# Scores, hop sums and elu kept in their PSUM banks, work moved from VectorE to ScalarE, and a new order of the work

## The diff under test

Layer 0: the row logit and the slope of the scores (Prelu with the row logit as bias) are made by ScalarE, in the scores' PSUM bank; exp works there too, and VectorE's first product with adj reads the bank. The sum of the hops and the bias is written back to its bank, and x1 is formed from there. Layer 1: the row logits and the slope are made by ScalarE in the bank, and VectorE's capping reads it. Elu: ScalarE makes relu(-h) and exp of its negative; VectorE's positive part is written back to the bank, and x2 is made from it. Third norm: VectorE computes -mean * rstd (norm_shift), ScalarE applies scale, shift and relu in one pass per graph. The two loads that ScalarE issued are issued by SyncE, whose list is the only one; the lists of all engines and the table of banks are ordered anew. The arithmetic of TensorE is the same, except that two of the warming matmuls near the start are dropped.

```diff
+        shift = sb("shift", [P, 2, G])
...
-        STEPS = {"att0": 3, "att1_cols": 3, "c0": 3, "bias_rows": 3, "leaky0": 2, "trans": 4, "masked1": 2, "parts": 2, "att1": 2, "norm0": 3, "norm1": 3, "norm2": 3, "norm3": 3,
...
+        STEPS = {"att0": 3, "att1_cols": 3, "c0": 3, "bias_rows": 3, "trans": 4, "att1": 2, "norm0": 3, "norm1": 3, "norm2": 3, "norm3": 3,
...
+            load_x(1)
+            load_columns()
+            load_wv_t()
+            load_weight("k2")
+            load_weight("k0")
+            load_weight("k1")
+            load_x(2)
...
+            def f_row_logit(n):
+                if n == 1:
+                    act.wait_ge(*upto("c0", 1))
+                again(act, "leaky0", n, 1)
+                act.wait_ge(*upto("sup2", n))
+                act.activation(row_logit[:, :], sup2[:, :, D], ACT.Identity, bias=c0[:, 0:1]).then_inc(sem["row_logit"], 1)
+
             def f_exp0(n):
+                scores = bank("COL_LOGITS0", n)[:, 0:G * N]
+                act.wait_ge(*upto("row_logit", n))
+                act.wait_ge(*upto("COL_LOGITS0", n))
+                for g in range(G):
+                    last = act.activation(scores[:, g * N:(g + 1) * N], scores[:, g * N:(g + 1) * N], ACT.Prelu,
+                                          bias=row_logit[:, g:g + 1], alpha=SLOPE)
+                last.then_inc(sem["leaky0"], 1)
                 act.wait_ge(*upto("leaky0", n))
-                act.activation(edge0[:, :, :], edge0[:, :, :], ACT.Exp).then_inc(sem["exp0"], 1)
+                act.activation(scores, scores, ACT.Exp).then_inc(sem["exp0"], 1)
 
...
+            def f_logits1(n):
+                act.wait_ge(*upto("COL_LOGITS1", n))
+                for g in range(G):
+                    scores = bank("COL_LOGITS1", n)[:, g * N:(g + 1) * N]
+                    last = act.activation(scores, scores, ACT.Prelu, bias=wh_logits[:, g, 0:1], alpha=SLOPE)
+                last.then_inc(sem["logits1"], 1)
...
+            def f_neg(n):
+                again(act, "x2", n, 1)
+                act.wait_ge(*upto("H_PRIME", n))
+                act.activation(neg_part[:, :, :], bank("H_PRIME", n).rearrange("p (g d) -> p g d", g=G), ACT.Relu, scale=-1.0)\
+                    .then_inc(sem["neg"], 1)
+
             def f_elu(n):
-                act.wait_ge(sem["parts"], 2 * n - 1)
-                act.activation(neg_part[:, :, :], neg_part[:, :, :], ACT.Exp).then_inc(sem["exp_neg"], 1)
+                act.wait_ge(*upto("neg", n))
...
+            def f_apply2(n):
+
+                again(act, "ZT", n, 1)
+                act.wait_ge(*upto("shift", n))
+                for g in range(G):
+                    act.activation(hn2[:, g, :], x2[:, g, :], ACT.Relu, bias=shift[:, n % 2, g:g + 1],
+                                   scale=rstd[2][n % 2][:, g:g + 1]).then_inc(sem["hn2"], 1)
...
-            act.dma_start(cols[:, :], att_cols).then_inc(sem["att_in"], 16)
-            act.dma_start(wv_t[:, :, :], by_chunk(l0_wv_t)).then_inc(sem["att_in"], 16)
...
+            def norm_shift(k, n):
+                dve.wait_ge(*upto(f"rstd{k}", n))
+                for g in range(G):
+                    last = dve.tensor_scalar(shift[:, n % 2, g:g + 1], mv[k][n % 2][:, g, 0:1], rstd[k][n % 2][:, g:g + 1], -1.0,
+                                             ALU.mult, ALU.mult)
+                last.then_inc(sem["shift"], 1)
...
-            def f_row_logit(n):
-                dve.wait_ge(*upto("c0", 1))
-                dve.wait_ge(*upto("sup2", n))
-                dve.tensor_scalar(row_logit[:, :], sup2[:, :, D], c0[:, 0:1], None, ALU.add).then_inc(sem["row_logit"], 1)
-
-            def f_logits0(n):
+            def f_transition(n):
                 again(dve, "TRANS_T", n, 1)
-                dve.wait_ge(*upto("COL_LOGITS0", n))
-                dve.wait_ge(*upto("row_logit", n))
-                for g in range(G):
-                    z = dve.tensor_scalar(edge0[:, g, :], bank("COL_LOGITS0", n)[:, g * N:(g + 1) * N], row_logit[:, g:g + 1], None, ALU.add)
-                z.then_inc(sem["leaky0"], 1)
-
-            def f_leaky0(n):
-                dve.wait_ge(sem["leaky0"], 2 * n - 1)
-                dve.scalar_tensor_tensor(edge0[:, :, :], edge0[:, :, :], SLOPE, edge0[:, :, :], ALU.mult, ALU.max)\
-                    .then_inc(sem["leaky0"], 1)
-
-            def f_transition(n):
                 dve.wait_ge(*upto("exp0", n))
                 dve.wait_ge(*adj_in(n))
                 for g in range(G):
-                    a = dve.tensor_tensor_reduce(out=edge0[:, g, :], in0=edge0[:, g, :], in1=adj_ij[n % 2][:, g, :], scale=1.0,
+                    a = dve.tensor_tensor_reduce(out=edge0[:, g, :], in0=bank("COL_LOGITS0", n)[:, g * N:(g + 1) * N], in1=adj_ij[n % 2][:, g, :], scale=1.0,
                                                  scalar=0.0, op0=ALU.mult, op1=ALU.add, accum_out=row_sum[:, g:g + 1])
...
             def f_hops(n):
-                dve.wait_ge(*upto("bias_rows", 1))
+                if n == 1:
+                    dve.wait_ge(*upto("bias_rows", 1))
+                dve.wait_ge(*upto("AGG0", n))
+                summed = bank("AGG0", n).rearrange("p (g d) -> p g d", g=G)
+                dve.tensor_tensor(summed, summed, per_graph(bsum), ALU.add).then_inc(sem["hops"], 1)
+
+            def f_x1(n):
                 again(dve, "parts", n, 3)
-                dve.wait_ge(*upto("AGG0", n))
-                dve.tensor_tensor(x1(n)[:, :, :], bank("AGG0", n).rearrange("p (g d) -> p g d", g=G), per_graph(bsum), ALU.add)\
-                    .then_inc(sem["hops"], 1)
-
-            def f_x1(n):
                 dve.wait_ge(*upto("hops", n))
-                dve.scalar_tensor_tensor(x1(n)[:, :, :], x1(n)[:, :, :], 0.0, x0(n)[:, :, :], ALU.max, ALU.add)\
-                    .then_inc(sem["x1"], 1)
+                dve.scalar_tensor_tensor(x1(n)[:, :, :], bank("AGG0", n).rearrange("p (g d) -> p g d", g=G), 0.0, x0(n)[:, :, :],
+                                         ALU.max, ALU.add).then_inc(sem["x1"], 1)
 
...
-            def f_logits1(n):
+            def f_maxima1(n):
                 again(dve, "H_PRIME", n, 1)
-                dve.wait_ge(*upto("COL_LOGITS1", n))
-                for g in range(G):
-                    z = dve.tensor_scalar(edge1[:, g, :], bank("COL_LOGITS1", n)[:, g * N:(g + 1) * N], wh_logits[:, g, 0:1], None, ALU.add)
-                z.then_inc(sem["logits1"], 1)
-
-            def f_maxima1(n):
+                dve.wait_ge(*upto("cap", n))
                 dve.wait_ge(*upto("logits1", n))
-                dve.scalar_tensor_tensor(edge1[:, :, :], edge1[:, :, :], SLOPE, edge1[:, :, :], ALU.mult, ALU.max)\
-                    .then_inc(sem["masked1"], 1)
-                dve.wait_ge(sem["masked1"], 2 * n - 1)
-                dve.wait_ge(*upto("cap", n))
-                dve.scalar_tensor_tensor(edge1[:, :, :], cap[:, :, :], NEG_INF, edge1[:, :, :], ALU.add, ALU.min)\
-                    .then_inc(sem["masked1"], 1)
-                dve.wait_ge(sem["masked1"], 2 * n)
+                scores = bank("COL_LOGITS1", n)[:, 0:G * N].rearrange("p (g n) -> p g n", g=G)
+                dve.scalar_tensor_tensor(edge1[:, :, :], cap[:, :, :], NEG_INF, scores, ALU.add, ALU.min).then_inc(sem["masked1"], 1)
+                dve.wait_ge(*upto("masked1", n))
                 dve.tensor_reduce(neg_max1[:, :], edge1[:, :, :], AX.X, ALU.max, negate=True).then_inc(sem["neg_max1"], 1)
 
...
-            def f_neg(n):
-                again(dve, "x2", n, 1)
-                dve.wait_ge(*upto("H_PRIME", n))
-                dve.tensor_scalar(neg_part[:, :, :], bank("H_PRIME", n).rearrange("p (g d) -> p g d", g=G), 0.0, None, ALU.min)\
-                    .then_inc(sem["parts"], 1)
-
             def f_pos(n):
+                dve.wait_ge(*upto("neg", n))
+                both = bank("H_PRIME", n).rearrange("p (g d) -> p g d", g=G)
+                dve.scalar_tensor_tensor(both, both, 0.0, x1(n)[:, :, :], ALU.max, ALU.add).then_inc(sem["parts"], 1)
+
+            def f_x2(n):
                 again(dve, "x2_biased", n, 1)
                 again(dve, "hn2", n, 1)
-                dve.scalar_tensor_tensor(x2[:, :, :], bank("H_PRIME", n).rearrange("p (g d) -> p g d", g=G), 0.0, x1(n)[:, :, :],
-                                         ALU.max, ALU.add).then_inc(sem["parts"], 1)
-
-            def f_x2(n):
                 dve.wait_ge(*upto("parts", n))
                 dve.wait_ge(*upto("exp_neg", n))
-                dve.scalar_tensor_tensor(x2[:, :, :], neg_part[:, :, :], -1.0, x2[:, :, :], ALU.add, ALU.add)\
-                    .then_inc(sem["x2"], 1)
+                dve.scalar_tensor_tensor(x2[:, :, :], neg_part[:, :, :], -1.0, bank("H_PRIME", n).rearrange("p (g d) -> p g d", g=G),
+                                         ALU.add, ALU.add).then_inc(sem["x2"], 1)
 
             def f_stats2(n):
                 dve.wait_ge(*upto("x2", n))
                 norm_stats(2, x2, n)
-
```

(315 more changed lines are left out.)

1236 lines of the change are left out of this document (526 added, 710 removed), and 54 rows, old and new, of the table BANK.

## The program it belongs to

```python
h = relu(layernorm(x)); x = x + L0(h, adj)            # graphs of 128 nodes, 256 features
#   Xw = h @ Wv + bv; e = leaky_relu(sj + si + ab, 0.2); a = adj * exp(e)
#   T = a / (rowsum(a) + 1e-12);  H = sum_k (T^k h) @ Wk[k] + bk[k], k = 0..2;  relu(H)
h = relu(layernorm(x)); x = x + L1(h, adj)
#   Wh = h @ W; e = leaky_relu(Wh1 + Wh2.T, 0.2); att = softmax(where(adj > 0.5, e, -9e15)) over rows
#   elu(att @ Wh)
h = relu(layernorm(x)); x = x + L2(h, adj)            # three GCN layers: adj @ (x @ W) + b, relu after two
h = relu(layernorm(x)); x = x + L3(h, nodemask, adj)  # 8 heads of 64: softmax(q k^T / 8) * 0.33
#   + 0.33 * adjacency + 0.33 * exp(-distance), times v, then W_out and b_out
```

## Where the time went without the edit

| | value |
|---|---|
| time, median of 3 | 333.68 us |
| the profiled execution | 333.67 us, span of its slowest core (6) 331.9 us |
| spans and granted clocks of cores 0 to 7 | 324.8 / 325.2 / 330.4 / 331.5 / 331.6 / 325.4 / 331.9 / 325.2 us; 0.989 / 0.983 / 0.964 / 0.959 / 0.959 / 1.000 / 0.959 / 0.984 |
| busy on core 6 | TensorE 311.3 us (94%), weight load 281.9 (85%), VectorE 251.1 (76%), ScalarE 170.5 (51%), GpSimd 118.8 (36%) |
| TensorE busy on core 5, by stage | 75 to 100 us: 24.02; 100 to 150: 48.24; 150 to 200: 49.01; 200 to 250: 48.41; 250 to 300: 49.48 |
| VectorE busy on core 5 in the same stages | 23.01; 45.16; 41.31; 38.28; 28.79 |
| other VectorE groups that the change takes away (core 6, busy us for all 8 pairs) | row logit 2.5 (313 ns each); row logits added to the scores 4.8 in layer 0 and 4.8 in layer 1 (343 ns each); slope of layer 1 3.3 (418 ns); relu after the third norm 3.4 (421 ns) |
| shortest VectorE operations on 128 x 2 | 192 ns for one (eps added to the variance) |

### Profiler output for the unedited kernel

The page is one execution under the profiler, slowest core; times in us unless marked ns, Lnnn a source line. Parts: engine busy times, 40 slices in busy tenths (PEclk is TensorE's granted clock), DMA queues, the critical chain, the costliest instruction groups (busy, mean ns, idle before and its releaser), DMA issues. The chain is left out here.

```text
span 331.9 us, 7150 instructions; the slowest of 8 cores (324.8 to 331.9 us)
## 1 busy us (share of the span) xinstructions
PE 311.3 (94%) x2475; PEld 281.9 (85%) x2475; DVE 251.1 (76%) x719; ACT 170.5 (51%) x566; POOL 118.8 (36%) x134
## 2 busy tenths in 40 slices
PE   8997877799999999999999899899999999999996
PEld 3796767688998889889998799799999798898985
DVE  1579687989998999869998848987776446854663
ACT  2343341445634946239348454657653579217671
POOL 2487561302241721126404312436103247321351
PEclk9589585999999999999999999999999999999999
DMA  6845410010100100000000001100001000110001
GB/s 155 271 88 160 137 34 16 1 42 10 32 32 19 33 18 2 1 32 2 18 0 4 0 6 44 34 2 18 2 0 34 0 3 1 34 34 2 1 2 63
DMA packets 12828, 11.47 MB, mean 35 GB/s; under 512 B 885, under 2 KB 11898, under 8 KB 12794
## 3 DMA queue, kind: packets, MB, share of 16 engines
q1 hardware_dynamic: 12378, 10.76, 10.8%
q10 hardware_dynamic: 416, 0.27, 0.4%
HBM read 8.93 MB, written 2.10 MB: 33 GB/s over the span
## 5 line engine op out<-in xcount | busy, mean ns | idle before, releaser
L356 POOL TENSOR_TENSOR rstd<-veps,expo 128x2 f32<-128x2 f32 x32 | 23.3, 728 | 85.6 <-DVE veps L903 85.3
L646 ACT ACTIVATE area_a<-ps,row_max 128x128 f32<-128x128 f32 x128 | 45.6, 416 | 5.6 <-DVE row_max L1130 5.6
L385 POOL TENSOR_TENSOR area_a<-area_a,inv_exps 128x512 f32<-128x512 f32 x32 | 33.0, 1043 | 22.2 <-DVE inv_exps L1135 22.2
L646 ACT ACTIVATION_READ_ACCUMULATOR area_a<-ps,row_max 128x1 f32 x128 | 32.8, 257 | 0.0
L908 DVE TENSOR_SCALAR hn<-x,mv,rstd 128x256 f32<-128x256 f32 x64 | 30.5, 520 | 2.6 <-POOL rstd L356 2.3
L1555 PE MATMUL ps<-k_hi,h_lo 128*128 128x256 f32 (+1 forms) x96 | 27.4, 332 | 3.5 <-DVE h_lo L912 3.5
L1555 PE MATMUL ps<-k_lo,h_hi 128*128 128x256 f32 (+1 forms) x96 | 29.3, 315 | 1.1 <-DVE edge L970 0.9
L895 DVE BATCH_NORM_STATS2 stats<-x 128x6 f32<-128x256 f32 x64 | 23.8, 413 | 6.7 <-DMA x<-x 6.6
L1555 PE MATMUL ps<-k_hi,h_hi 128*128 128x256 f32 (+1 forms) x96 | 28.4, 305 | 0.0
L1130 DVE TENSOR_REDUCE row_max<-ps 128x4 f32<-128x512 f32 x32 | 21.3, 680 | 8.5 <-PE ps L1555 8.4
L1555 PEld LDWEIGHTS ps<-k_lo,h_hi 128*128 128x128 f32 x96 | 20.6, 215 | 2.7 <-issue 1.4
(11 more groups left out here) (175 smaller groups left out, 965.4 us busy)
## 6 DMA issues: line engine op xcount, KB each, us to landing
x<-x SPq DMA_DIRECT2D x8, 256.0 KB, 2.8
out_x<-x SPq DMA_DIRECT2D x8, 256.0 KB, 2.1
area_a<-l_wqkv SPq DMA_DIRECT2D x3, 512.0 KB, 5.1
adj_ij<-adj SPq DMA_DIRECT2D x8, 128.0 KB, 2.2
adj_ji<-adj_t SPq DMA_DIRECT2D x8, 128.0 KB, 2.2
area_b<-l_wk SPq DMA_DIRECT2D x3, 256.0 KB, 6.4
area_c<-l_w SPq DMA_DIRECT2D x2, 256.0 KB, 5.4
area_c<-l_wout SPq DMA_DIRECT2D x1, 512.0 KB, 4.0
```

Of the source, the lines that this page charges most:

```text
L356: gp.tensor_tensor(rstd[k][n % 2][:, :], veps[k][n % 2][:, :], expo[:, :], ALU.pow).then_inc(sem[f"rstd{k}"], 1)
L385: gp.tensor_tensor(half(exps, q), half(exps, q), half(inv_exps, q).unsqueeze(2).broadcast_to([P, HALF, N]), ALU.mult)\
L646: e = act.activation(half(exps, q)[:, i, :], bank(f"dots{q}", n)[:, i * N:(i + 1) * N], ACT.Exp, bias=half(row_max, q)[:, i:i + 1], accum_ ...
```

## Forecast, written ahead of the run

TensorE was taken to bound the kernel, the gain being its idle time: 6 us between 30 and 75 us, 1 up to 150 and perhaps 1 at the start, so 333.7 - 8 = 325.7 us, range 319 to 331.

## On the chip

Faster: a run takes 4.6% less time than it did.

The change makes the kernel faster: 318.34 us (median of 4 runs, 316.64 to 319.32) against 333.69 us, a ratio of 0.9535 (95% interval 0.9474 to 0.9596). That is 15.3 us, 4.6%. One of the four executions of the kernel with the old operations in the new order (experiment 2) took 379.2 us, with the clock of four cores at 0.79 to 0.81; it is left out of that kernel's ratio.

What follows compares the result with a forecast made beforehand.

Steps and rivals of the forecast that it cites:

- where 6 were forecast: 30 to 75 us: of TensorE's 10.3 us idle time 6 are won; chains of waits for single results keep part.
- where 1 was: 75 to 150 us: TensorE is idle 2.7 us, of which 1 is won.
- 13 us leave VectorE: 30 to 75 us: about three pairs of graphs fall there, so some 13 us of VectorE's work go.
- 34 us less work on VectorE: Whole kernel, eight pairs: slopes, row logits, negative part and third normalisation leave VectorE, net 34 us, 4.2 a pair.
- Behind 150 us: After 150 us: TensorE is over 96% busy and VectorE has slack; no gain was counted.
- the slow cores' clock loss: Slowest core: core 6, clock 0.52 between 10 and 20 us, ends 6.5 us behind core 5; loss kept.
- TensorE's own work as unchanged: Whole kernel: the change leaves TensorE's own work as it was; no gain was counted.
- its 8 us: Whole kernel: the total gain forecast, 333.7 - 8 = 325.7 us.
- At the start: Start of the kernel: x arrives before the bias rows, perhaps 1 us won.
- 0.3 us a pair for x1: VectorE's x1 pass: without going through SBUF it falls from 1.02 to 0.68 us, 0.3 a pair more.
- The counter-case: The 250 us without idle time: TensorE waits for held banks, one microsecond a pair plus clock, 338 us; slower 0.09.

Runs made afterwards that it cites:

- experiment 2: The kernel after with its load list, banks and order, but the operations as they were before, against the kernel before: 352.65 us, ratio 1.0558.

## Looking back

### Why the prediction was right in direction and too small

**The main cause of the measured outcome** is that the order of the work and of the banks was made anew around the moved operations; neither the moves nor the order gives the gain without the other. Two kernels with the same operations (row logits, slopes, negative part and third norm on ScalarE, every result in SBUF) took 331.9 us in the old order and 321.4 us in the new one. The whole change read as a chain of kernels: before 333.7; the moves alone, in the old order, 331.9 (-1.8); the new order 321.4 (-10.6); results kept in their banks 318.3 (-3.0). The steps depend on the order in which they are made: with the old operations in the new order (in one placing of their calls) the kernel took 352.7 us, 19 us more than before, so on that path the moves are worth 31.3 us and the order costs.

- **What bounds the kernel.** The prediction read TensorE as the bound, idle 10.3 us between 30 and 75 us behind a VectorE busy 9.7 us of every 10. On that core 5.7 us came back there, where 6 were forecast, and 1.3 us from 75 to 150 where 1 was. The match is in part luck: core 5 had the most idle time there, and the mean of the eight cores fell by 4.1 us (8.85 to 4.72), of which the moves alone gave 2.2 us and the kept banks 1.8. Nor did 13 us leave VectorE in this stretch, as forecast: it is still busy 41.8 of the 45 us on core 5 (42.8 before); more of the work falls in it (140 instructions of VectorE for 133, though a pair has fewer). And the prediction took VectorE's busy time for work. In the kernel before, two passes of the normalisation that take 0.8 us together elsewhere (median 0.41 each) took 4.9 us while GpSimd made the low parts of two weights (core 5; start, us):

```profile
34.77 2.39 POOL L351 TENSOR_TENSOR wk_lo<-area_a,wk_hi 128x1024 fp32r<-128x1024 f32 x1
37.15 2.36 POOL L351 TENSOR_TENSOR wv_lo<-area_a,wv_hi 128x1024 fp32r<-128x1024 f32 x1
```

```profile
34.75 4.90 DVE L908 TENSOR_SCALAR hn<-x,mv,rstd 128x256 f32<-128x256 f32 x2
```

- **What was credited with the gain: this step failed.** The prediction let 34 us less work on VectorE (31.8 measured) turn into less idle time of TensorE, and gave the new order nothing. With the moves alone in the old order VectorE was busy 226.1 us in place of 251.1, and TensorE was still idle 22.4 us of 328.6 (20.6 of 331.9 before). What these moves won between 30 and 75 us (2.2 us, mean of the cores) was lost again behind it: 1.1 us more idle time from 75 to 150 and 1.8 more from 150 to 300. The new order then took 3.0 and 3.6 us away in these two stretches and 3.3 us of busy time. The waits are for single results in lists of fixed order, so it matters where producer and consumer stand.

- **Behind 150 us** the prediction saw TensorE over 96% busy and expected nothing. It was idle 3.1 us there and is idle 0.2 us now, so 2.9 us were missed. The gaps were few waits (1.6 us for the attention of layer 1 the longest), which an order can close however much slack VectorE has.

- **The time in which TensorE is busy: this step failed too.** The prediction kept the slow cores' clock loss, and took TensorE's own work as unchanged, so its 8 us are idle time alone. From slowest core to slowest core 6.2 us of idle time were won (20.6 to 14.4) and 8.3 us of busy time (311.3 to 303.0), some 4.7 of them by the clock, whose mean rose from 0.959 to 0.973. That waiting can cost clock as well was shown by taking one stall away: in the kernel after TensorE is idle 2.5 to 4.4 us between 40 and 50 us, and all eight cores have a clock of 0.66 to 0.83 there; with the value and key weights' low parts made by VectorE it is idle at most 0.2 us, and all eight have 1.00. The Trainium skill, "TensorE: Matmul & The Clock Gate", section "What's actually happening", says that the throttled state is the default and that activity releases it; the trace agrees in this stretch. On average of the eight cores that kernel has 2.5 us less idle time (14.4 to 11.9) and 1.8 us less busy time (300.1 to 298.3), and it gained 3.7 us as a whole. It is no fixed price: in the kernel before, core 5 was idle 8.0 us between 30 and 50 us and had 1.00 throughout.

- **At the start** a gain of 1 us was forecast for x arriving ahead of the bias rows; TensorE's idle time up to 30 us rose by 0.3 us on core 5 and by 2.0 us on average of the eight (2.9 to 4.9) instead. On core 5 it waits there 2.9 us for the scaled transition of the first pairs and 0.8 us (1.2 on core 0) for the attention weights, which now stand in the one queue behind x.

- **Results kept in the banks.** The 0.3 us a pair for x1 fits the averages (1.02 to 0.69 us) but not how they arise: the median is 0.69 us both ways, and before one pass of the eight took 2.45 us on core 6. What reading the bank spares is a stall now and then. With hop sum and elu's positive part alone sent through SBUF again the kernel took 320.6 us, 2.3 us more, and one x1 pass took 2.7 us; that this is close to 8 x 0.3 is chance. With the scores as well it took 321.4.

- **The counter-case** was that held banks make TensorE wait, 338 us. It does not happen in the kernel after, but it is real: with held banks under the old order and table of banks the kernel took 360.5 us, and TensorE waited 11.5 us in three waits for the end of the transition, whose bank other matmuls needed (0.9 us of the longest only because the bank is released later than it is read). With the same moves and no held bank it took 331.9. So the counter-case was far under-priced for an order that is not made for it, and the new order with its table of banks takes it away.

Summed on the mean of the eight cores, 13.8 us shorter: 7.4 us are less busy time of TensorE (307.5 to 300.1), and 6.4 less idle time, namely 4.1 between 30 and 75 us, 1.5 up to 150 and 2.9 up to 300, with 2.0 lost at the start. The slowest core gained 14.5 us. What of the new order's 10.6 us is the lists and what the table of banks was not tried, as each is valid only with the other; nor were the loads or the two warming matmuls taken apart.

### What to carry to other kernels

Where one engine works through a fixed list and is over 90% busy, taking work from the engine that feeds it is not yet a gain: the waits are for single results, and the 25 us relieved here were worth 1.8 us until the order was made anew, which was worth 10.6. A new order is made for its operations: with the old ones put back in it the kernel lost 19 us. A result kept in its PSUM bank takes as many passes as one in SBUF and spares some of them a stall, but keeps the bank from its next writer; do it together with a new assignment of banks (3 us won here, 28.6 lost in the old one). Do not forecast from the one core that looks cleanest: 8.3 of the slowest core's 14.5 us were busy time of TensorE, where core 5, at full clock before, shows 1.3 of 10.8. Before counting a feeding engine's busy share as work, look for instructions whose longest time is far above the median, and for what another engine does in just that stretch.

### What the runs showed of the hardware

- A VectorE pass from SBUF to SBUF can stand still while a GpSimd pass over SBUF runs: two passes of 0.28 us took 4.68 us, ending with GpSimd's two low parts, and 0.48 us together with these gone. A pass with one operand in PSUM is not held up in the same place (kernel before, core 6; the GpSimd pass ends at 45.06 us, the two passes that read a bank take their usual time, the SBUF pass ends only behind it):

```profile
42.69 2.37 POOL L351 TENSOR_TENSOR wv_lo<-area_a,wv_hi 128x1024 fp32r<-128x1024 f32 x1 [0.95 <-ACT wv_hi L511]
```

```profile
42.72 0.61 DVE L965 TENSOR_SCALAR edge<-ps,row_logit 128x128 f32<-128x128 f32 x2 [0.96 <-PE ps L1665]
...
43.66 1.67 DVE L970 SCALAR_TENSOR_TENSOR edge<-edge 128x256 f32<-128x256 f32 x1
```

  The Trainium skill, "SBUF — State Buffer", section "SBUF: two separate sides", says that VectorE and GpSimd take a shared pair of ports as an exclusive lock, held for a whole instruction, in VectorE's case for a two-port mode or two SBUF inputs; the trace agrees that one blocks the other, and no run here tells which of the two cases a pass is.
- Without such a stall x1's pass over 512 columns takes 0.69 us whether its operands are both in SBUF or one is in PSUM (medians 690 and 692 ns).
- The normalisation with relu on ScalarE takes 616 ns for 256 columns with scale and bias from SBUF columns, a relu of 256 columns from a bank with a bias column alone 485 to 504 ns, and ScalarE's plain copies from a bank of the same size 387 to 403 ns. The Trainium skill, "ScalarE: Activation LUTs", section "What ACT_TABLE_LOAD costs", gives about 93 ns for each such column operand; by this estimate two of them, 186 ns, account for most of the difference between copy and normalisation.
